# Attention product as three high and low products, in a reordered last pass; key-value product split in the first pass

### What does this kernel compute?

```python
x = x + _L0_conv_ref(_gn(x), ...)
# layer 1, on _gn(x), d = 256, N = 784
qkv = einsum('bchw,oc->bohw', x, qkv_w) + qkv_b
q, k, v = split(qkv.reshape(B, 3 * d, N), 3, axis=1)
q = _feature_map(q); k = _feature_map(k)        # (relu(t) + EPS)^2, over its norm
kmean = mean(k, axis=2)
z = einsum('bd,bdn->bn', kmean, q)[:, None, :] + EPS
vkT = einsum('bin,bjn->bij', v * scale, k * scale)
attn = einsum('bij,bjn->bin', vkT, q) / z       # the attention product
rms = sqrt(mean(attn * attn, axis=1, keepdims=True) + EPS)
attn = attn / rms * norm_w[None, :, None]
dw = depthwise_5x5(v) + dwc_b
x = x + einsum('bdhw,cd->bchw', attn + dw, proj_w) + proj_b
```

### What does the change do?

In the first pass VectorE writes the key-value product as two tiles of type float32r: a copy of the accumulator, and the accumulator minus that copy. The key sums go to a tile and a DRAM tensor of their own. The store and load of the product are twice as large, and each has a small transfer of the sums beside it.

In the last pass ScalarE copies the squared queries into a float32r tile `th`, VectorE subtracts it from them into `tl`, and the attention product becomes three products for each block of input channels (high with high, high with low, low with high), all with float32r operands. On TensorE both attention blocks of the first pixel part go ahead of the key-mean product; on ScalarE the eviction of them goes ahead of `y_high`; on VectorE the last projections, the two new subtractions and the convolution's additions are interleaved anew.

```diff
@@ -64,7 +64,7 @@
 HP = (0, 16 * IMG, N)
 QP = N * 2 // 7
 QS = (0, QP, 2 * QP, N - QP)
-FRONT_LOOP = 4
+FRONT_LOOP = 8
 BACK_LOOP = 8
 
 
@@ -136,7 +136,8 @@
         if out is not None:
             hd = nc.dram_tensor("hd", (B, P, 2, CC, IMG * RW), F16).ap()
             vd = nc.dram_tensor("vd", (QC, P, B, QW * BLK), F32).ap()
-            kd = nc.dram_tensor("kd", (B, P, CC, C + 1), F32).ap()
+            kd = nc.dram_tensor("kd", (B, P, 2, CC, C), F32).ap()
+            km = nc.dram_tensor("km", (B, P, CC), F32).ap()
             gd = nc.dram_tensor("gd", (C + 1, GT), F32).ap()
             od = nc.dram_tensor("od", (QC, P, B, NB * QW), F32).ap()
             wh = keep("sb", "wh", [P, CC, 4 * C], F16)
@@ -147,10 +148,10 @@
             t_in = [keep("sem", f"t_in{k}", None) for k in range(TB)]
             o_out = [keep("sem", f"o_out{k}", None) for k in range(2)]
             with nc.sbuf_tensor("tz", [P, TB, TC, GT], F32) as tz:
-                keys_and_values(nc, x1s, hd, vd, kd, gd, lw, rows, l1c, cst, col, mv1, dwc, wh, wl, kc, idm, pbc, tz, t_in)
+                keys_and_values(nc, x1s, hd, vd, kd, km, gd, lw, rows, l1c, cst, col, mv1, dwc, wh, wl, kc, idm, pbc, tz, t_in)
                 with nc.sbuf_tensor("ot", [P, 2, B, QW, NB], F32) as ot:
                     depthwise(nc, vd, gd, od, tz, t_in, ot, o_out)
-                    attention(nc, x1s, hd, kd, od, out, col, wh, wl, kc, idm, pbc, tz, o_out)
+                    attention(nc, x1s, hd, kd, km, od, out, col, wh, wl, kc, idm, pbc, tz, o_out)
 
 
 def routed_conv(nc, xv, route, wmix, consts, cols, wpair, x1s, cst, col, mv1):
@@ -797,7 +798,7 @@
     return ((hi_w, hi_m), (hi_w, lo_m), (lo_w, hi_m))
 
 
-def keys_and_values(nc, x1s, hd, vd, kd, gd, lw, rows, l1c, cst, col, mv, dwc, wh, wl, kc, idm, pbc, tz, t_in):
+def keys_and_values(nc, x1s, hd, vd, kd, km, gd, lw, rows, l1c, cst, col, mv, dwc, wh, wl, kc, idm, pbc, tz, t_in):
 
 
     eps, gavg = col[:, 0:1], cst[:, 0:P]
@@ -829,7 +830,8 @@
         kn = sb("kn", [P, NB])
         kr = sb("kr", [P, 2, NB])
         dt = sb("dt", [P, 2, QC, QW, BLK])
-        vk = sb("vk", [P, 2, CC, C + 1])
+        vk = sb("vk", [P, 2, 2, CC, C], F32R)
+        kv_sum = sb("kv_sum", [P, 2, CC])
 
         pk = [psum(f"pk{k}") for k in range(4)]
         ps = psum("ps")
@@ -883,7 +885,10 @@
 
             def store_product(s, par):
                 sp.wait_ge(vk_ok, s + 1)
-                sp.dma_start(image_of(kd, s), vk[:, par]).then_inc(vk_out[par], 16)
+                k, m = (kd[s], km[s]) if isinstance(s, int) else (
+                    kd[bass.ds(s, 1)].rearrange("z p a c n -> (z p) a c n"), km[bass.ds(s, 1)].rearrange("z p c -> (z p) c"))
+                sp.dma_start(k.rearrange("p a c n -> p (a c n)"), vk[:, par].rearrange("p a c n -> p (a c n)").bitcast(F32)).then_inc(vk_out[par], 16)
+                sp.dma_start(m, kv_sum[:, par]).then_inc(vk_out[par], 16)
 
             load(0, 0)
             for dst, src in ((wf[:, :, :], lw), (bkb[:, :], rows), (kc[:, :], l1c), (dr[:, :, :], dwc)):
@@ -915,7 +920,7 @@
             for k in range(2):
                 sp.wait_ge(h_out[k], 32 * (B // 2))
                 sp.wait_ge(d_out[k], 16 * (B // 2))
-                sp.wait_ge(vk_out[k], 16 * (B // 2))
+                sp.wait_ge(vk_out[k], 32 * (B // 2))
 
         @block.scalar
         def _(act):
@@ -1017,11 +1022,12 @@
                 last.then_inc(dt_ok, 1)
 
             def product(s, par, half):
-                need(dve, vk_out[par], 16 * half)
+                need(dve, vk_out[par], 32 * half)
                 for c in range(CC):
                     dve.wait_ge(v_full[c], s + 1)
-                    last = dve.tensor_copy(vk[:, par, c], pv[c][:, 0:C + 1])
-                    last.then_inc(v_free[c], 1)
+                    step(dve.tensor_copy(vk[:, par, 0, c], pv[c][:, 0:C]))
+                    dve.tensor_tensor(vk[:, par, 1, c], pv[c][:, 0:C], vk[:, par, 0, c], ALU.subtract)
+                    dve.tensor_copy(kv_sum[:, par, c:c + 1], pv[c][:, C:C + 1]).then_inc(v_free[c], 1)
                 dve.wait_ge(v_free[CC - 1], s + 1)
                 dve.nop().then_inc(vk_ok, 1)
 
@@ -1240,7 +1246,7 @@
                 dve.tensor_copy(*pair(n)).then_inc(dve_free, 1)
 
 
-def attention(nc, x1s, hd, kd, od, out, col, wh, wl, kc, idm, pbc, tz, od_out):
+def attention(nc, x1s, hd, kd, km, od, out, col, wh, wl, kc, idm, pbc, tz, od_out):
 
 
     ov = out.rearrange("b (c p) h w -> b p c (h w)", c=CC)
@@ -1254,7 +1260,10 @@
         xr, af = [room[:, 2 * C * NB + k * 2 * CC * N:2 * C * NB + (k + 1) * 2 * CC * N].rearrange(
             "p (a c n) -> p a c n", a=2, c=CC) for k in range(2)]
         hq = sb("hq", [P, 2, 2, CC, IMG * RW], F16)
-        vk = sb("vkf", [P, 2, CC, C + 1])
+        vk = sb("vkf", [P, 2, 2, CC, C], F32R)
+        kms = sb("kms", [P, 2, CC])
+        th = sb("th", [P, CC, N], F32R)
+        tl = sb("tl", [P, CC, N], F32R)
         kmb = sb("kmb", [P, CC, 32])
         tf = sb("tf", [P, CC, N])
         sq = sb("sq", [P, CC, N])
@@ -1275,7 +1284,7 @@
             "kz_full", "kz_free", "ss_full", "ss_free", "ms_full", "ms_free", "d_full", "d_free")]
         b_full, b_free = [sem(f"b_full{k}") for k in range(2)], [sem(f"b_free{k}") for k in range(2)]
         hq_in, vk_in, wt_in, xr_in, o_out = [[sem(f"{n}{k}") for k in range(2)] for n in ("hq_in", "vk_in", "wt_in", "xr_in", "x_out")]
-        tf_ok, tsq_ok, kmb_ok = [sem(n) for n in ("tf_ok", "tsq_ok", "kmb_ok")]
+        tf_ok, tsq_ok, tl_ok = [sem(n) for n in ("tf_ok", "tsq_ok", "tl_ok")]
         asq_ok, fs_ok, sf_ok, yh_ok, yl_ok, xr_ok, ro_ok, dv = [sem(n) for n in (
             "asq_ok", "fs_ok", "sf_ok", "yh_ok", "yl_ok", "xr_ok", "ro_ok", "dv2")]
         block = ctx.enter_context(nc.Block())
@@ -1303,7 +1312,10 @@
                 else:
                     h = hd[bass.ds(s, 1)].rearrange("z p a c n -> (z p) a c n")
                 sp.dma_start(hq[:, par].rearrange("p a c n -> p (a c n)"), h.rearrange("p a c n -> p (a c n)")).then_inc(hq_in[par], 16)
-                sp.dma_start(vk[:, par], image_of(kd, s)).then_inc(vk_in[par], 16)
+                k, m = (kd[s], km[s]) if isinstance(s, int) else (
+                    kd[bass.ds(s, 1)].rearrange("z p a c n -> (z p) a c n"), km[bass.ds(s, 1)].rearrange("z p c -> (z p) c"))
+                sp.dma_start(vk[:, par].rearrange("p a c n -> p (a c n)").bitcast(F32), k.rearrange("p a c n -> p (a c n)")).then_inc(vk_in[par], 16)
+                sp.dma_start(kms[:, par], m).then_inc(vk_in[par], 16)
 
             def load_conv(s, par):
                 if not (isinstance(s, int) and s < 2):
@@ -1356,15 +1368,18 @@
                     full(act, a_free, A(s, QJ + n))
                 act.activation(both(tf, h), both(tf, h), ACT.Square, bias=col[:, 0:1]).then_inc(tf_ok, 1)
 
+            def queries_high(s, h):
+                act.wait_ge(tf_ok, 4 * s + 2 * h + 1)
+                act.activation(both(th, h), both(tf, h), ACT.Copy).then_inc(tf_ok, 1)
+
             def queries_square(s):
-                act.wait_ge(tf_ok, 2 * s + 2)
+                act.wait_ge(tf_ok, 4 * s + 3)
                 act.activation(sq[:, :, :], tf[:, :, :], ACT.Square).then_inc(tsq_ok, 1)
 
             def key_mean(s, par, half):
-                act.wait_ge(vk_in[par], 16 * (half + 1))
+                act.wait_ge(vk_in[par], 32 * (half + 1))
                 for c in range(CC):
-                    last = act.activation(kmb[:, c], mean_px, ACT.Copy, scale=vk[:, par, c, C:C + 1])
-                last.then_inc(kmb_ok, 1)
+                    act.activation(kmb[:, c], mean_px, ACT.Copy, scale=kms[:, par, c:c + 1])
 
             def root(s):
                 act.wait_ge(ss_full, s + 1)
@@ -1406,12 +1421,14 @@
                     scale(r)
                 if live:
                     queries(s, 0)
+                    queries_high(s, 0)
                     queries(s, 1)
+                    queries_high(s, 1)
                     queries_square(s)
+                    attended(s, par, 0)
                 if before:
                     y_high(r, rp, 0)
                 if live:
-                    attended(s, par, 0)
                     root(s)
                 if before:
                     y_high(r, rp, 1)
@@ -1455,22 +1472,24 @@
                 conv = pd[:, 0:(HP[h + 1] - HP[h]) // IMG * RW][:, ::-1].rearrange("p (a b) -> p a b", b=RW)[:, :, 0:IMG]
                 dve.scalar_tensor_tensor(part, conv, 1.0 / WS, part, ALU.mult, ALU.add).then_inc(d_free, 1)
 
+            def queries_low(s, h):
+                dve.wait_ge(tf_ok, 4 * s + 2 * h + 2)
+                dve.tensor_tensor(both(tl, h), both(tf, h), both(th, h), ALU.subtract).then_inc(tl_ok, 1)
+
             def y_low(r, rp, h):
                 dve.wait_ge(yh_ok, 2 * r + h + 1)
                 dve.tensor_tensor(both(yl, h), both(af[:, rp], h), both(yh, h), ALU.subtract).then_inc(yl_ok, 1)
 
-            def project(r, rp, h):
```

(35 more changed lines are left out.)

### What does the profiler show before the change?

The page is one execution under the profiler, slowest core; times in us unless marked ns, Lnnn a source line. Parts: engine busy times, 40 slices in busy tenths (PEclk is TensorE's granted clock), DMA queues, the critical chain, the costliest instruction groups (busy, mean ns, idle before and its releaser), DMA issues. The chain is left out here.

```text
span 2525.7 us, 50878 instructions
## 1 busy us (share of the span) xinstructions
PE 2319.1 (92%) x19130; PEld 1538.0 (61%) x19130; DVE 1624.0 (64%) x2945; ACT 1523.9 (60%) x2824; POOL 336.3 (13%) x196
## 2 busy tenths in 40 slices
PE   2579999999999999987999999978879999999998
PEld 2346666666666666644666666678875556555554
DVE  6677777777777777737777777611114666666665
ACT  5756666666666665526777777611116667667664
POOL 5752222222222222200000000000000000000000
PEclk7689999999999999998999999989989999999998
DMA  7748576757575756424665666779965555555553
GB/s 283 262 176 283 206 252 203 252 203 249 206 249 198 245 209 219 163 85 166 200 205 193 197 201 210 283 302 423 424 279 187 198 194 192 192 194 200 189 190 124
DMA packets 195062, 561.36 MB, mean 222 GB/s; under 512 B 13777, under 2 KB 96210, under 8 KB 190674
## 3 DMA queue, kind: packets, MB, share of 16 engines
q1 hardware_dynamic: 185746, 510.89, 56.7%
q0 software_dynamic: 9152, 48.17, 5.3%
HBM read 387.78 MB, written 171.22 MB: 221 GB/s over the span
## 5 line engine op out<-in xcount | busy, mean ns | idle before, releaser
L748 PE MATMUL pc<-xh,wdh 128*128 128x392 f16 x1536 | 510.2, 332 | 12.8 <-issue 6.5
L748 PE MATMUL pc<-xl,wdh 128*128 128x392 f16 x1536 | 510.2, 332 | 0.0
L748 PE MATMUL pc<-xh,wdl 128*128 128x392 f16 x1536 | 509.5, 332 | 0.0
L693 PEld LDWEIGHTS pm<-bg,wr 128*128 128x128 f16 x6456 | 227.4, 99 | 87.8 <-issue 32.9
L693 PE MATMUL pm<-bg,wr 128*128 128x64 f16 x6456 | 237.4, 195 | 44.1 <-DVE pm L538 32.1
L531 DVE SCALAR_TENSOR_TENSOR wdl<-pm,wdh 128x512 f16<-128x512 f32 x192 | 131.8, 688 | 168.8 <-ACT sm L409 93.6
L1214 PE MATMUL pq<-dq,tz 128*128 128x224 f32 x1024 | 206.5, 366 | 35.4 <-issue 18.0
L557 DVE SCALAR_TENSOR_TENSOR xg<-pc,xg 128x392 f32<-128x392 f32 x384 | 204.4, 560 | 52.7 <-PE pc L748 44.0
L1214 PEld LDWEIGHTS pq<-dq,tz 128*128 128x128 f32 x1024 | 202.2, 199 | 39.9 <-issue 19.9
L334 POOL TENSOR_TENSOR xl<-xw,xh 128x1568 f16<-128x1568 f32 x64 | 189.4, 2959 | 213.7 <-ACT xh L451 213.5
L748 PEld LDWEIGHTS pc<-xh,wdl 128*128 128x128 f16 x1536 | 150.9, 98 | 108.6 <-issue 4.8
(11 more groups left out here) (160 smaller groups left out, 4233.5 us busy)
## 6 DMA issues: line engine op xcount, KB each, us to landing
wr<-wpair SPq DMA_DIRECT2D x252, 512.0 KB, 4.0
tz<-gd SPq DMA_DIRECT2D x16, 2112.0 KB, 14.1
vd<-dt SPq DMA_DIRECT2D x32, 1024.0 KB, 6.3
dq<-vd SPq DMA_DIRECT2D x8, 4096.0 KB, 29.7
od<-ot SPq DMA_DIRECT2D x8, 3584.0 KB, 20.2
hq<-hd SPq DMA_DIRECT2D x32, 896.0 KB, 4.9
tz<-od SPq DMA_DIRECT2D x32, 896.0 KB, 4.9
x1s<-xg POOLq DMA_DIRECT2D x64, 392.0 KB, 3.7
```

Source lines behind the costliest of these rows:

```text
L693: last = pe.matmul(dst, w[:, wk, jb * P:(jb + 1) * P], bg[:, gk].rearrange("p (b j) -> p b j", b=GS), start=(n == 0 and jb == 0), stop=(n ...
L748: last = pe.matmul(pc[k][:, 0:NT], wk[:, H, PH * cd + k, i, :], xk[:, i, c, k, dy:dy + IMG, :], start=(cd == 0 and wk is wdh and xk is xh) ...
```

### What were the times without the change?

| | us |
|---|---|
| median of 3 runs | 2523.56 (2523.28 to 2525.97) |
| profiled execution, own time | 2527.63 |
| its span | 2525.7 |
| TensorE matmul busy (PE) | 2319.1 (92%) |
| VectorE busy (DVE) | 1624.0 (64%) |
| ScalarE busy (ACT) | 1523.9 (60%) |
| mean granted clock | 0.964 of full speed |

### What did the forecast say?

The prediction took the last pass as bound by TensorE and summed -52 (attention product), +8 (new waits) and +2 (first pass) to -42 us. It forecast 2481 us, 8 times in 10 between 2466 and 2500.

### Faster or slower?

The edit saved 0.9% of the run time.

The changed kernel takes 2501.89 us (2496.46 to 2505.53, 4 runs) where the kernel before takes 2523.47 us: ratio 0.991, 95% interval 0.9891 to 0.9929. That is 21.6 us less; the forecast was 42 us less.

What follows compares the result with a forecast made beforehand.

Steps and rivals of the forecast that it cites:

- TensorE is busy 306 of 310 us, so what the product takes is paid in full: Last pass: TensorE was taken as the bound, so the attention product's whole TensorE time counts; VectorE 196, ScalarE 209 us.
- Six float32r products cost what six float16 ones do, 52 us saved: Last-pass attention: 0.19 us a product, 1.14 instead of 1.60 us per 448-pixel block; 1.6 us an image, 52 over 32.
- The case feared most: Last-pass attention: float32r at 0.40 us a product, 2.4 us per 448-pixel block, some 90 us more; slower overall given 0.11.
- 0.2 to 0.3 us of new waits an image, 8 us: Last pass: TensorE waits for ScalarE's added copies and VectorE's added subtractions, 1.8 and 1.9 us an image; charged 8 us.
- The doubled transfers fit: Transfers of the key-value product, doubled in size, were to fit into a DMA share of 0.53 to 0.56.
- The forecast's 0 to 3 us for the first pass: First pass: VectorE gains about 1 us an image; the added time was taken as 0 to 3 us.
- The room: First pass: TensorE busy 375 of 400 us and VectorE 286, read as leaving space for VectorE's added work.
- -52 + 8 + 2: Whole kernel: attention product saving, new TensorE waits in the last pass, and first-pass cost, summed to -42 us.

### Why was the prediction wrong: the order of the work carried most of the gain, and the split gave little?

**The outcome's main cause.** The forecast put the whole gain on the split of the attention product and gave the new order of work no price; that missing term is the step that failed, and with it the size given to the split. The two were run apart on the chip:

| kernel | us | against the kernel before |
|---|---|---|
| before | 2525.2 | |
| new order alone, single float32 products | 2504.1 | -21.0 |
| split alone, old order | 2540.7 | +15.5 |
| both (the change) | 2500.7 | -24.5 |

The new order alone gives 21.0 of the 24.5 us (ratio 0.9917, interval 0.99 to 0.9933). The split in the old order makes the kernel slower, and on top of the new order it gives only 3.4 us. The two do not simply add: with the split in place the new order is worth 40 us, as VectorE's added subtraction lengthens a wait that the old order has.

The kernel works on one image per slot in its last pass, with TensorE as the limit. TensorE's slot, from start to start of its steps in the timelines:

| step of TensorE, us | before | order alone | changed |
|---|---|---|---|
| square sum, queries, last projection | 6.61 | 6.62 | 6.62 |
| 4 transposes | 0.48 | 0.48 | 0.47 |
| spread of the scale | 0.76 | 0.67 | 1.13 |
| key-mean product | 0.92 | 0.78 | 0.78 |
| attention, 448 pixels, two blocks | 3.35 | 3.07 | 2.55 |
| 4 transposes | 0.59 | 0.57 | 0.57 |
| square sum of the queries | 0.92 | 0.91 | 0.91 |
| 3 + 3 transposes | 0.82 | 0.82 | 0.66 |
| attention, 336 pixels, two blocks | 2.26 | 2.26 | 2.04 |
| first projection | 2.37 | 2.36 | 2.37 |
| slot | 19.08 | 18.54 | 18.10 |

**"TensorE is busy 306 of 310 us, so what the product takes is paid in full": right as to the limit, wrong as a measure of what can be saved.** The order alone left TensorE busy for 200 of 200 us and yet cut the slot by 0.54 us: 0.28 us in the two attention blocks, 0.14 where the two 32-column products stand together, 0.09 in the spread. Over 32 images 0.54 us is 17 us of the 21.

About half of the 0.54 us is a wait. In the kernel before, the transposes between the two attention blocks wait for VectorE's first convolution addition, which stands behind both scalings: it ends at 2225.96 us and they start at 2226.01, and it is the same 0.05 to 0.06 us in each of 29 slots. That costs 0.14 us ahead of them, and 0.12 more as the second transpose then starts 0.225 us after the first and not 0.11. With the order alone the addition stands between the scalings and ends 1.1 us before the transposes. With the split in the old order it stands behind a subtraction of 1.09 us too, and the same wait is 1.25 us of a slot of 19.41.

The other half is one passage fewer into the 32-column products and one fewer out of them: the step ahead of them takes 0.09 us more (the spread 0.76 and 0.67 us), they themselves 0.14 more ahead of 128-column products (0.92 and 0.78 us). Whether VectorE's move alone, or TensorE's alone, would have taken the wait away was not run.

The duration of a matmul record reaches past the start of the next (1.77 us for a block whose successor starts after 1.75), so both the wait and the passages are covered and the busy share shows none; the idle time of the weight loads names the wait (19.5 us in 28 slots, 0.70 each, a good part of which they would stand anyway). The Trainium skill, "Perfetto Trace Analysis", on identifying the most contended engine, says that the busy share of matmuls is no good measure of how close a kernel is to its limit, as they are pipelined; these runs agree, 200 of 200 us at two slot lengths. What makes a passage from one kind of product to another cost about 0.1 us no row shows.

**"Six float32r products cost what six float16 ones do, 52 us saved": the size was off.** Against the kernel before the four blocks went from 5.61 to 4.59 us, 1.02 us and not the forecast 1.6, and 0.28 of that belongs to the order. Against the order alone the split saves 0.74 us in the blocks and 0.16 in the transposes between them. A float32r product of 448 columns takes 0.206 us to the next where a float16 one takes 0.19, of 336 columns 0.156 where 0.143, and the first of them behind another kind takes 0.29 and 0.24 us. With float16 parts in the same places the four blocks take 3.97 us, which is what the forecast took for float32r; the slot fell to 17.76 us and the kernel to 2489.6, so float32r in place of float16 cost 11 us in all. The weight load of a float32r product lasts 189 to 190 ns, that of a float16 one 97 to 100; both run beside the product ahead, so that the longer load explains the 0.013 to 0.017 us is a guess. The Trainium skill, "TensorE: Matmul & The Clock Gate", on Fast Weight Load, says that the quick load is on for 128 weights of a type other than FP32; in this trace float16 loads in about half of float32's time, which agrees, and float32r takes as long as float32 (189 ns for `pv<-kv`). The case feared most, a float32r column no faster than a float32 record (2613 us), did not come.

**"0.2 to 0.3 us of new waits an image, 8 us": the wait was named rightly and sized too low.** VectorE's subtraction of 1.08 us stands between its last two projection additions; the second of them frees the accumulator that the second half of the spread needs. The row names 0.30 us of idle time, but by starts the spread stands for 0.47 us (0.56 us from its fourth product to its fifth, 0.10 between the others). With that subtraction left out, and the high part multiplied in place of the low one, the slot fell by 0.48 us and the kernel by 15.9 us. So this wait takes back half of what the split saves in products and transposes (0.90 us).

**"The doubled transfers fit": true of the passes, not of the place where one ends.** In the last pass TensorE does not wait for them. At the end of the first pass the next stage's first load waits for the last stores, 8.5 us after their issue where it was 3.5; with the key sums in the same transfer as the product the kernel was 3.9 us faster and that gap 5.4 us. The forecast's 0 to 3 us for the first pass held: it grew by 1.0 us, though VectorE has 1.1 us more to do in an image. The room was read from too wide a window, which opens 70 us before that pass's first key-value product; from 1200 to 1600 us TensorE's records cover 400 of 400 us and VectorE is busy for 302.

So the forecast's -52 + 8 + 2 became, for the split on top of the new order, about -29 for products and transposes (0.90 us x 32), +15 for the stalled spread and some +7 in the first pass and at its end; the order, which had no term, added -21. The three make -7 where 3.4 us were measured; the first stage, which the change leaves alone, ends up to 4 us apart from profile to profile (first key-value product at 1167.4 to 1170.9 us), and that is the size of the rest. Of the measured gain 21 us came from the term that the forecast did not have: that it had the right sign by a clear margin was luck.

### What carries over to other kernels?

When a change both rewrites an operation and moves work on the engine that sets the pace, price the move by itself: count how often that engine changes from one kind of product to another, and measure each step from start to start, since a busy share of 100% can still hide half a microsecond in 19. Where TensorE's matmul records leave no gap, look at the idle time of its weight loads and at what ended just before each step started: here a releaser that ends 0.05 us before the step, slot after slot, was a wait that no matmul row named. Put extra work of a feeding engine behind, not ahead of, the operation that frees an accumulator. Small transfers that are free in a pass can cost where one stage waits for the last store of another.

### What did the runs show of the hardware that was not expected?

- A step of TensorE costs more when the next is of another kind: 16 products of 32 output columns take 0.78 us ahead of 16 like them and 0.92 ahead of 128-column float32 products, and the spread takes 0.76 us ahead of the 32-column products and 0.67 ahead of 128-column ones. Two float32 blocks of 448 pixels take 3.07 us together and 3.35 apart, but 0.14 of that is a wait.
- Matmul records cover short waits: 0.14 us in each slot showed in no matmul row, and of a stall of 0.47 us the row named 0.30, of one of 1.25 us 1.10.
- A float32r product streams almost like a float16 one (0.206 and 0.19 us for 448 columns, 0.156 and 0.143 for 336), and a float32 product takes two records of 0.38 to 0.40 us. The weight load of float32r is as long as float32's, 189 to 190 ns against 97 to 100 for float16.
- 8 bytes in each of 128 partitions, stored beside a 512 KB transfer, held the end of a stage for 3 to 4 us.
